# Later loading of layer 0's stack weights, and an earlier place for the first stack's copy

### What does this kernel compute?

```python
hidden = x                                   # (B, 32, 64)
for i, (w, b) in enumerate(zip(weights, biases)):
    z = einsum('bhd,bfd->bhfd', hidden, x).reshape(B, hidden.shape[1] * 32, 64)
    y = relu(einsum('bcd,oc->bod', z, w) + b[None, :, None])    # 128 outputs
    if i == 0: hidden, direct = y[:, :64], y[:, 64:]
    else:      direct = y
    finals.append(direct)
z = concatenate(finals, axis=1).sum(-1)      # (B, 192)
h = relu(concatenate([z, dense_ctx], 1) @ W_top1 + b_top1)
y = relu(h @ W_top2 + b_top2) @ W_top3
```

### Which lines change?

The load of `w0_st` moves on ScalarE's queue from behind the weights of the pairs to behind the bias columns `cols`. VectorE folds the halves after `products_alone(0)` instead of after `low_x(0)`. ScalarE rounds them after `keep_rights(1, 0)` instead of after `keep_rights(0, 0)`. VectorE lowers them (`low_stack`) after `products_plain(1)` instead of after `products_alone(0)`. SyncE issues the copies of the first set's stack at the head of step t = 2, ahead of the loads of tile 5, instead of between the two halves of these loads; the other stacks stay where they were.

```diff
--- before.py
+++ after.py
@@ -444,6 +444,8 @@
             load_x(sp, 3, [1])
             for t in range(TILES):
                 u = t + X_SLOTS
+                if t == ALONE - PAIR_TILES:
+                    stack_pair(ALONE // PAIR_TILES)
                 if 0 < t and u < TILES:
                     sp.wait_ge(x_written[u], 32)
                     sp.wait_ge(other_ready, u - OTHER_SLOTS - SPREAD + 1)
@@ -453,7 +455,7 @@
                     sp.wait_ge(z_made[1], t + 1)
                     load_x(sp, u, [0])
                 n = t // PAIR_TILES + 1
-                if t % PAIR_TILES == 0 and ALONE <= PAIR_TILES * n < TILES:
+                if t % PAIR_TILES == 0 and ALONE < PAIR_TILES * n < TILES:
                     stack_pair(n)
                 if 0 < t and u < TILES:
                     sp.wait_ge(z_made[0], t + 1)
@@ -580,7 +582,6 @@
 
             act.dma_start(select_in, selection).then_inc(select_loaded, 16)
             act.dma_start(w0_ab, w0_pairs).then_inc(w0_in, 16)
-            act.dma_start(w0_st, w0_stacks).then_inc(w0_stack_in, 16)
             act.wait_ge(select_loaded, 16)
             for k, n, offset, step in ((UNIT + 1, 1, 0, LEFT0_STEP), (0, UNIT, 0, RIGHTS), (UNIT, 1, HALF, RIGHTS)):
                 nc.scalar.activation(select[:, k:k + n, :], view(select_in, offset, [[1, n], [step, GROUPS], [1, FIELDS]]),
@@ -590,15 +591,16 @@
             write_x(act, 0, 1)
             act.dma_start(w1p[:], w1_blocks[:, 0:PAIR, :]).then_inc(w1p_in, 16)
             act.dma_start(cols[:], columns).then_inc(cols_in, 16)
+            act.dma_start(w0_st, w0_stacks).then_inc(w0_stack_in, 16)
             round_x(0)
             keep_left(0)
             round_x(1)
             keep_rights(0, 0)
-            act.wait_ge(stack_folded, 1)
-            nc.scalar.activation(wp[0:STACK, :, :], w0[0:STACK, KIND_STACK:KINDS, :], ACT.Copy).then_inc(wp_high, 1)
             keep_rights(0, 1)
             keep_left(1)
             keep_rights(1, 0)
+            act.wait_ge(stack_folded, 1)
+            nc.scalar.activation(wp[0:STACK, :, :], w0[0:STACK, KIND_STACK:KINDS, :], ACT.Copy).then_inc(wp_high, 1)
             act.wait_ge(cols_in, 16)
             hidden_out(0, 0)
             round_weights(slice(0, SPLIT_AT[0]), w1s, w1s_in)
@@ -773,14 +775,13 @@
             dve.wait_ge(w0_folded, 1)
             nc.vector.tensor_copy(w0[0:FIELDS, 0, :], w0_ab[0:FIELDS, 0, 0, :]).then_inc(w0_folded, 1)
             low_x(0)
-            dve.wait_ge(w0_stack_in, 16)
-            nc.vector.tensor_tensor(w0[:, KIND_STACK:KINDS, :], w0_st[:, 0, :, :], w0_st[:, 1, :, :],
-                                    ALU.add).then_inc(stack_folded, 1)
             products_spread(0, 0)
             low_x(1)
             products_spread(0, 1)
             products_alone(0)
-            low_stack()
+            dve.wait_ge(w0_stack_in, 16)
+            nc.vector.tensor_tensor(w0[:, KIND_STACK:KINDS, :], w0_st[:, 0, :, :], w0_st[:, 1, :, :],
+                                    ALU.add).then_inc(stack_folded, 1)
             for h in range(2):
                 products_spread(1, h)
             products_alone(1)
@@ -794,6 +795,7 @@
             low_short(0)
             low1(1, 0)
             products_plain(1)
+            low_stack()
             for t in range(SPREAD):
                 sum_direct(t)
             products1(0, 1)
```

### What does the profiler show before the change?

The page is one execution under the profiler, slowest core; times in us unless marked ns, Lnnn a source line. Parts: engine busy times, 40 slices in busy tenths (PEclk is TensorE's granted clock), DMA queues, the critical chain, the costliest instruction groups (busy, mean ns, idle before and its releaser), DMA issues.

```text
span 275.8 us, 3053 instructions; the slowest of 8 cores (272.5 to 275.8 us)
## 1 busy us (share of the span) xinstructions
PE 263.6 (96%) x926; PEld 173.1 (63%) x926; DVE 233.9 (85%) x172; ACT 207.0 (75%) x228; POOL 234.7 (85%) x83
## 2 busy tenths in 40 slices
PE   2898999999979999999999999999999999999995
PEld 1333374646738586767767585858676776758684
DVE  0358999988985999999879999898979999894972
ACT  3157992988958888988878896969698887869440
POOL 4752889888998899999999999998989898989900
PEclk9997999999999999999999999999999999999999
DMA  5689899999999779897988396959595694000000
GB/s 132 127 217 260 172 222 221 226 149 225 242 225 258 171 162 233 173 176 178 223 189 193 74 231 155 229 128 221 119 221 121 149 217 129 0 2 0 1 0 0
DMA packets 22422, 43.94 MB, mean 159 GB/s; under 512 B 13667, under 2 KB 14453, under 8 KB 18566
## 3 DMA queue, kind: packets, MB, share of 16 engines
q1 hardware_dynamic: 20310, 41.53, 68.0%
q0 software_dynamic: 1024, 1.05, 2.2%
q10 hardware_dynamic: 1072, 1.17, 1.8%
HBM read 40.32 MB, written 2.10 MB: 154 GB/s over the span
## 4 chain that ended last, share of the span: by engine, by line
POOL 58%; issue 29%; PE 6%; DMA 2%; ACT 2%; DVE 2%; another core or an unknown queue 1%; ACTq 0%; POOLq 0%; DVEq 0%
POOL zl L334 49%; POOL rows L325 6%; DMA z<-in_w 2%; PE y L941 2%; POOL w1l L348 2%; PE y L947 1%; DVE z L670 1%; ACT xrot L551 1%; PE other L1039 1%; ACT topA L518 0%; ACT w1h L579 0%; POOL za L342 0%; PE topA L1033 0%; PE y L927 0%
## 5 line engine op out<-in xcount | busy, mean ns | idle before, releaser
L334 POOL TENSOR_TENSOR zl<-z,zh 128x2048 fp32r<-128x2048 f32 x43 | 196.7, 4601 | 9.8 <-ACT zh L535 9.0
L730 DVE TENSOR_TENSOR z<-topA,xrot 128x2048 f32<-128x2048 f32 x48 | 109.2, 2276 | 0.6 <-issue 0.6
L535 ACT ACTIVATE zh<-z 128x2048 fp32r<-128x2048 f32 x46 | 87.3, 1910 | 9.8 <-DVE z L730 9.0
L518 ACT ACTIVATE topA<-y,cols 32x512 f32<-32x512 f32 (+1 forms) x96 | 62.3, 649 | 18.2 <-PE y L890 15.5
L941 PE MATMUL y<-zh,w1l 128*128 128x512 f32 x184 | 71.6, 389 | 0.0
L941 PE MATMUL y<-zh,w1h 128*128 128x512 f32 x184 | 71.6, 389 | 0.0
L871 PE MATMUL y<-z,w 128*128 128x512 f32 x128 | 59.7, 609 | 1.4 <-ACT xrot L551 0.8
L947 PE MATMUL y<-zl,w1h 128*128 128x512 f32 x184 | 54.7, 420 | 0.2 <-POOL zl L334 0.2
L947 PEld LDWEIGHTS y<-zl,w1h 128*128 128x128 f32 x184 | 34.4, 188 | 14.0 <-issue 7.0
L871 PEld LDWEIGHTS y<-z,w 128*128 128x128 f32 x128 | 24.5, 194 | 28.3 <-issue 25.8
L941 PEld LDWEIGHTS y<-zh,w1l 128*128 128x128 f32 x184 | 34.5, 188 | 7.4
(11 more groups left out here) (70 smaller groups left out, 182.0 us busy)
## 6 DMA issues: line engine op xcount, KB each, us to landing
xrot<-x_rows SPq DMA_DIRECT2D x120, 256.0 KB
xoth<-x_rows SPq DMA_DIRECT2D x56, 64.0 KB
x_rows<-rows SPq DMA_DIRECT2D x31, 64.0 KB, 7.6
zps<-zqh SPq DMA_DIRECT2D x12, 64.0 KB, 5.3
z<-in_w ACTq DMA_DIRECT2D x1, 640.0 KB, 5.8
z<-in_w SPq DMA_DIRECT2D x1, 640.0 KB, 9.7
rows<-in_table,table_rows POOLq DMA_INDIRECT x32, 7.2
xlow<-x_rows SPq DMA_DIRECT2D x8, 64.0 KB
```

What stands on the lines that cost most here:

```text
L334: nc.gpsimd.tensor_tensor(zl[:, i, :, :], z[:, i, :, :], zh[:, i, :, :].bitcast(F32), ALU.subtract).then_inc(z_low[i], 1)
L518: nc.scalar.activation(left[dst:dst + n, i, :], l0_out(t)[DIRECT + h:DIRECT + h + n, :], ACT.Relu, bias=bias0[DIRECT + h:DIRECT + h + n, : ...
L535: nc.scalar.activation(zh[:, i, :, :], z[:, i, :, :], ACT.Copy).then_inc(z_high[i], 1)
L730: nc.vector.tensor_tensor(z[:, i, :, :], hidden, x, ALU.mult).then_inc(z_made[i], 1)
```

### How long did it take before?

| what | value |
|---|---|
| time, median of 3 runs | 277.09 us (276.93 to 278.8) |
| the profiled execution's own time | 277.62 us |
| its span (slowest core, core 7; others from 272.5 us) | 275.8 us |
| TensorE (PE) busy | 263.6 us, 96% |
| GpSimd (POOL) busy | 234.7 us, 85% |
| VectorE (DVE) busy | 233.9 us, 85% |
| ScalarE (ACT) busy | 207.0 us, 75% |
| DMA queue q1, share of the 16 engines' span | 68.0% |
| HBM traffic over the span | 154 GB/s |

### Did it help?

Run time went up by 4.2%.

The changed kernel took 289.91 us against 277.94 us for the kernel before (medians of four runs each). The ratio is 1.0418, with a 95% interval of 1.037 to 1.0467: about 11.6 us slower. The profiled execution took 288.8 us.

A forecast was written before the change was run, and what follows sets the result against it. The prediction took TensorE to bound the kernel from about 30 us. Its terms, -1.1 (stack), -0.5 (first fields) and +0.5 (rounding and lowering), summed to -1.1 us: from 277.09 to 276.0 us, range 273.9 to 278.0 us.

The forecast's parts named there:

- the size of the lowering: In VectorE's full stretch, no slack: lowering priced at 0.42 us; with the rounding up to 0.8 us back, taken as 0.5.
- The front: Before the first gathers: 256 KB taken out of the queues shortens ScalarE's 6.51 us wait for first fields by 0.5 us.
- strongest way to the other side: Both insertions reach TensorE whole, postponed 256 KB delay layer 1's split weights or tile 1's fields 1 us, core 4 last: 278.3 us.
- The stack's earlier copy: First stack issued some microseconds earlier on SyncE: TensorE's 1.68 us wait goes, worth 0.6 to 1.7 us, taken as 1.1.
- The rounding on ScalarE: Ahead of the first hidden outputs: 0.41 us, part of up to 0.8 us coming back with the lowering, taken as 0.5.
- The metric: Time is the slowest core's; core 4 ends 0.6 us ahead of core 7, limiting the stack's gain to 0.6 to 1.7 us.

### Why was the prediction wrong?

**The main cause.** The forecast was 276.0 us, and the kernel took 289.91 us. The slowdown comes from the lowering of the stack weights, an instruction of 0.42 us that was moved on VectorE to where GpSimd is about to start three arithmetic instructions in a row. Where a core reaches it 0.33 us behind the start of the first of them it takes 6.94 us, TensorE stands still for 6.27 us, and its granted clock is 0.50 from 50 to 55 us. With that one instruction moved to where GpSimd still issues gathers (its DMAs for embedding rows), three instructions earlier on VectorE, the ratio to before fell from 1.0418 to 1.0114. On a core whose first 40 us were just as slow (granted clock 0.51 from 18 to 32 us on both), the end then came at 278.9 instead of 287.0 us. With the lowering moved another 1.3 us later, seven of eight cores took 5.76 to 6.96 us for it and ended at 282.1 to 285.3 us, while the one that got in ahead of GpSimd ended at 274.2 us.

**The second cause.** The other 1.1% is the late load: with the load put back in front of the first gathers as well, the ratio was 0.9987 (0.9946 to 1.0028). Together these two moves account for the whole loss. By which way the late load costs this is in part argued, as said below.

**The step that failed: the size of the lowering.** The prediction priced the moved lowering at 0.42 us of VectorE's time, because the rows of before show it with that length. There it ran while GpSimd issued gathers. The prediction saw that VectorE has no slack in the new place and that TensorE waits for what stands behind it, and both were right. It did not ask what GpSimd does at that moment. The trace could have told. Both operands (`w`, `wp`) lie in SBUF, as in one other subtraction of this stretch (L753 in the kernel before), which already held up a gather there (2.09 instead of 0.94 us). And behind the new place, which is where the direct sums L758 start, GpSimd had one gather left before its arithmetic. Timeline of the kernel before, core 7:

```profile
35.35 2.28 DVE L753 TENSOR_TENSOR zl<-z,zh 128x2048 fp32r<-128x2048 f32 x1
36.36 2.09 POOL L325 DMA_INDIRECT rows<-in_table,table_rows  x1 [0.27 <-issue]
...
38.69 1.27 DVE L758 TENSOR_REDUCE sum_low<-y 64x8 f32<-64x512 f32 x2
38.73 0.94 POOL L325 DMA_INDIRECT rows<-in_table,table_rows  x1 [0.27 <-issue]
39.69 4.57 POOL L334 TENSOR_TENSOR zl<-z,zh 128x2048 fp32r<-128x2048 f32 x1
```

So the new place had a lead of 1.0 us, one gather. On the seven unharmed cores of the changed kernel that lead was there (0.87 to 0.93 us). On the core that lost, VectorE's subtraction began one gather later in GpSimd's row, no gather was left behind the held one, and the lead was gone. The Trainium skill, "SBUF — State Buffer", section "SBUF: two separate sides", calls the port pair that VectorE and GpSimd share an exclusive lock that the first one keeps for its whole instruction, also where VectorE's instruction has two SBUF inputs and GpSimd's reads SBUF. The trace agrees on who waits: the same instruction took 6.94 us on one core and 0.41 us on another, and a product with a PSUM operand kept its 2.29 us beside GpSimd's subtraction. It differs on how long: the wait outlasted the first GpSimd instruction and went on over all three.

**The front: the sign was wrong.** The prediction gave the late load a gain of 0.5 us. The first fields did come sooner, and by more than that: tile 0's were rounded at 10.2 us instead of 11.2 us (medians of the eight cores). But the postponed 256 KB now share the queues with tile 1's fields, which were rounded at 15.8 instead of 14.3 us. A core can then show a long low clock: on the worst core of the changed kernel TensorE was busy for 6.08 of the 8 us before 18 us, and the granted clock was 0.51 from 18 to 32 us. In the trace of the kernel before it was at least 0.88 in that stretch on all eight cores. What tips a core over is not settled: another core of the same run was busy for only 5.44 of these 8 us and kept its full clock. What the late load costs is measured by putting it back with the lowering out of the way: the ratio to before fell from 1.0114 to 0.9987, about 3.5 us. The prediction's strongest way to the other side had this delay, at 1 us, but left out the clock. A slow front also leads to the main cause. On the core with the low clock VectorE, which depends on TensorE's matmuls, was 2.5 us behind a core that escaped in the same execution (the lowering starts at 43.44 against 40.96 us), and GpSimd's arithmetic only 1.2 us (43.11 against 41.88 us). The difference is one gather, and with it the lead of 0.9 us is gone. How often the late load brings this about was not measured: with the load put back and the lowering left late, two of four runs still took 286 us.

**The stack's earlier copy: right in mechanism, too large in size.** The wait of 1.68 us on the slowest core disappeared as forecast. It was priced at 1.1 us of the time; alone it gave a ratio of 1.0011 (0.9969 to 1.0053), so no gain can be measured. A wait of 1.7 us stood on two cores (275.7 and 275.8 us), shorter ones of 0.60 and 0.24 us on two others, and a core without any ended at 275.2 us.

**The rounding on ScalarE.** Its 0.41 us ahead of the first hidden outputs were feared as part of up to 0.8 us. With rounding and fold left in their new places, the load put back and the lowering moved among the gathers, the ratio to before was 0.9987, so the rounding costs nothing that can be measured.

**The metric.** The prediction added mean costs along one core. The loss here is a race. The trace shows one of eight cores losing it; by their spans (283.2 to 288.2 us) and clocks (0.964 to 0.97), four and two cores probably did in two other executions. The time of the slowest core turns that into a loss in every run.

### What carries over to other kernels?

Before a short VectorE instruction with both inputs in SBUF is moved, look at what GpSimd runs at the new place: its price there can be the rest of GpSimd's whole run of arithmetic, not its own length. Count the lead in GpSimd's instructions and not only in microseconds: here it came in steps of one gather, and a place with one gather left was a place with one slip left. Give such an instruction a place with several of GpSimd's DMA issues still ahead, or leave it in an idle gap at the start. Moving a load out of the first transfers only moves its traffic onto the next ones: look at who waits for those, and whether TensorE's clock is at stake.

### What was not expected of the hardware?

- VectorE did not get its turn between GpSimd's instructions. The lowering waited for three in a row, 4.56, 1.26 and 1.25 us, and was done only 0.29 us behind the third, though its turn had come 0.33 us behind the start of the first. On seven cores of another run, with the lowering 1.3 us later in the program, it was the same: done 0.28 to 0.30 us behind the third.
- GpSimd's gather issues wait too: one that normally takes 0.94 us took 2.46 us on core 0 and 2.50 us on core 2 of the changed kernel while VectorE subtracted two SBUF tensors (2.28 us). The Trainium skill, "SBUF — State Buffer", section "SBUF: two separate sides", says that GpSimd cannot write the descriptors of its DMAs while VectorE runs an instruction in a two-port performance mode; here a plain subtraction of two SBUF tensors held up the issue as well.
- A stall of TensorE costs more than its length: 7.05 us of standing still, plus a granted clock of 0.50 and 0.54 in the ten microseconds from 45 us on, put a core 9.1 us behind one of the same execution that had escaped. The lowering itself had cost it 6.5 us.
